# Second product of a feed-forward as Strassen's seven block products, in seven of eight tiles

### Which function is being tuned?

```python
def ffn(x, W_fc, W_proj):                       # W_fc 4096x1024, W_proj 1024x4096
    h = square(relu(einsum('bsd,fd->bsf', x, W_fc)))
    y = einsum('bsf,df->bsd', h, W_proj)
    mem, n = 0, 0
    for _ in range(5):                          # y is the same in each step
        mem = 0.9 * mem + y - (mem > 1)
        n += mem > 1
    return n / 5

x = x + 0.5 * ffn(layernorm(x), W_fc, W_proj)
x = x + attention(layernorm(x))                 # causal, 16 heads of 64
x = x + 0.5 * ffn(layernorm(x), W_fc, W_proj)   # the change acts here
```

### What does the change do?

In tiles 1 to 7 of the second feed-forward the second product is computed by Strassen's identity. h of a tile (512 tokens by 4096) and W_proj (4096 by 1024) are cut in four blocks each: h by halves of 256 tokens and halves of 2048 features (`h4(a, b, q)`: token half a, feature half b, quarter q of the features), W_proj by feature half and output half (`b4(a, b, q)`). Seven products of blocks, each 32 matmuls of 128 tokens by 512 outputs, take the place of eight. VectorE makes five sums of weight blocks once, during tile 0: three in new buffers (`t4`), two in place of blocks of W_proj. In each tile it makes five sums of h blocks (three in `s`, two in place), combines the seven products in three float32 buffers `y`, and counts spikes on 1024 columns (two groups of 128 tokens) at a time, from SBUF. ScalarE copies two of the products from PSUM.

The new buffers take the place of most of W_fc, so from tile 1 on it is streamed from DRAM in 16 blocks of 512 KB a tile through a ring of four. The normalised input has one buffer instead of two. Relu goes to a float32 buffer and the square is taken from it. W_fc is laid out in DRAM in 16 blocks rather than 8. The first feed-forward keeps its order of work; its functions are split off from those of the second.

Memory:

```diff
         f3 = dict(wfc=[f3w[j] for j in range(8)], wpr=[f3p[j] for j in range(8)],
-                  h=sb(ph, "f3h", [128, 32 * TOK], BF16),
-                  lnt=[f3l0, sb(ph, "f3lnt1", [128, 8 * TOK], BF16)],
-                  xr=[sb(ph, f"f3xr{i}", [128, D], F32) for i in range(3)],
-                  cnt=[sb(ph, f"f3cnt{i}", [128, 512], BF16) for i in range(2)])
+                  r=[sb(ph, f"f3r{i}", [128, 512], F32) for i in range(2)],
+                  h=sb(ph, "f3h", [128, 32 * TOK], BF16), lnt=f3l,
+                  s=sb(ph, "f3s", [128, 16 * 256], BF16),
+                  xr=[sb(ph, f"f3xr{i}", [128, 1024], F32) for i in range(3)],
+                  y=[sb(ph, f"f3y{i}", [128, 1024], F32) for i in range(3)],
+                  cnt=sb(ph, "f3cnt", [128, 1024], BF16))
+    with ExitStack() as ph:
+
+        sb(ph, "f3ring", [128, 8192], BF16)
+        f3t = [[sb(ph, f"f3t{m}{i}", [128, 4096], BF16) for i in range(2)] for m in range(3)]
 
 
     const_in, dve_step, eps_set = sem("const_in"), sem("dve_step"), sem("eps_set")
     identb_in, turn_mm, turn_out = sem("identb_in"), sem("turn_mm"), sem("turn_out")
     x0_in = [sem(f"x0_in{i}") for i in range(3)]
```

TensorE:

```diff
+    def ffn3_pe(pe):
+        t, f = f3, FS[1]
+        h, wpr = t["h"], t["wpr"]
+
+        def g1(i, lo, hi):
+            if lo == 0:
+                pe.wait_ge(f["lnt_in"][0], 16 * (i + 1))
+                if i >= 2:
+                    pe.wait_ge(f["m_copy"], 2 * (i - 1))
+            for fk in range(lo, hi):
+                u = 16 * (i - 1) + fk // 2
+                if i == 0 and fk % 4 == 0:
+                    pe.wait_ge(f["wf_in"][fk // 4], 16)
+                elif i and fk % 2 == 0:
+                    pe.wait_ge(f["ring_in"][u % 4], 16 * (u // 4 + 1))
+                if 32 * i + fk >= 4:
+                    pe.wait_ge(f["h_relu"], 32 * i + fk - 3)
+                if i >= 2 and fk == 2:
+                    pe.wait_ge(f["m_read"], 8 * (i - 2) + 7)
+                for dk in range(8):
+                    if i == 0:
+                        w = wfc_of(t, fk, dk)
+                    else:
+                        c = (u % 2) * 2048 + dk * 256 + (fk % 2) * 128
+                        w = t["wfc"][u % 4 // 2][:, c:c + 128]
+                    x = pe.matmul(PB[fk % 4], w, t["lnt"][:, dk * TOK:(dk + 1) * TOK], start=dk == 0, stop=dk == 7)
+                x.then_inc(f["h_psum"], 1)
+
+        g1(0, 0, 16)
+        for _ in fill_pe(pe, NT):
+            pass
+        g1(0, 16, 32)
+        pe.wait_ge(AS["f_out"], DVE_UPTO[-1])
+        for k, (a, b) in enumerate(QUARTER):
+            if k >= 2:
+                pe.wait_ge(f["y_read"], k - 1)
+            for r in range(2):
+                for fk in range(32):
+                    if k == 0 and r == 0:
+                        if fk % 4 == 0:
+                            pe.wait_ge(f["wp_in"][fk // 4], 16)
+                        pe.wait_ge(f["h_done"], fk + 1)
+                    x = pe.matmul(PB[4 + 2 * (k % 2) + r],
+                                  h[:, fk * TOK + a * 256 + r * 128:fk * TOK + a * 256 + (r + 1) * 128],
+                                  wpr[fk // 4][:, (fk % 4) * 1024 + b * 512:(fk % 4) * 1024 + (b + 1) * 512],
+                                  start=fk == 0, stop=fk == 31)
+            x.then_inc(f["y_psum"], 1)
+
+        def product(bank, left, right, first, last, done):
+            for c in range(4):
+                for r in range(2):
+                    x = pe.matmul(PW[bank][:, r * 512:(r + 1) * 512], left[:, c, r * 128:(r + 1) * 128], right[:, c, :],
+                                  start=first and c == 0, stop=last and c == 3)
+            x.then_inc(done, 1)
+
+        for i in range(1, NT):
+            g1(i, 0, 32)
+            made, read = 12 * (i - 1), 8 * (i - 1)
+
+            if i == 1:
+                pe.wait_ge(f["t_made"], 20)
+                pe.wait_ge(f["y_read"], 4)
+            else:
+                pe.wait_ge(f["m_read"], read - 2)
+            pe.wait_ge(f["h_done"], 32 * i + 16)
+            for q in range(4):
+                product(2, h4(0, 0, q), t4(0, q), q == 0, q == 3, f["m_psum"])
+
+            pe.wait_ge(f["h_relu"], 32 * i + 32)
+            for q in range(4):
+                pe.wait_ge(f["s_made"], made + q + 1)
+                product(1, s4(q), b4(1, 1, q), q == 0, q == 3, f["s_used"])
+
+            if i > 1:
+                pe.wait_ge(f["m_read"], read)
+            for q in range(4):
+                pe.wait_ge(f["s_made"], made + 4 + q + 1)
+                product(3, s4(q), t4(1, q), q == 0, q == 3, f["s_used"])
+
+            pe.wait_ge(f["h_done"], 32 * i + 32)
+            for q in range(4):
+                product(0, h4(1, 1, q), t4(2, q), q == 0, q == 3, f["m_psum"])
+
+            pe.wait_ge(f["m_copy"], 2 * i - 1)
+            for q in range(4):
+                pe.wait_ge(f["s_made"], made + 8 + q + 1)
+                product(2, s4(q), b4(0, 0, q), q == 0, q == 3, f["s_used"])
+
+            pe.wait_ge(f["m_read"], read + 3)
+            for q in range(4):
+                pe.wait_ge(f["s_placed"], 8 * (i - 1) + q + 1)
+                product(1, h4(0, 1, q), b4(1, 0, q), q == 0, q == 3, f["m_psum"])
+
+            pe.wait_ge(f["m_read"], read + 4)
+            for q in range(4):
+                pe.wait_ge(f["s_placed"], 8 * (i - 1) + 4 + q + 1)
+                product(3, h4(1, 0, q), b4(0, 1, q), q == 0, q == 3, f["m_psum"])
```

ScalarE and VectorE:

```diff
+    QUARTER = ((0, 1), (1, 0), (0, 0), (1, 1))
+
+    def h4(a, b, q):
+        return c3(f3["h"], 32)[:, 16 * b + 4 * q:16 * b + 4 * q + 4, 256 * a:256 * a + 256]
+
+    def s4(q):
+        return c3(f3["s"], 16)[:, 4 * q:4 * q + 4, :]
+
+    def b4(a, b, q):
+        return c3(f3["wpr"][4 * a + q], 4)[:, :, 512 * b:512 * b + 512]
+
+    def t4(m, q):
+        return c3(f3t[m][q // 2], 8)[:, 4 * (q % 2):4 * (q % 2) + 4, :]
...
+    def ffn3_act(a):
+        t, f = f3, FS[1]
+
+        def square(n):
+            a.wait_ge(f["h_relu"], n + 1)
+            a.activation(t["h"][:, (n % 32) * TOK:(n % 32 + 1) * TOK], t["r"][n % 2][:], AF.Square
+                         ).then_inc(f["h_done"], 1)
+
+        for i in range(NT):
+            for fk in range(32):
+                n = 32 * i + fk
+                a.wait_ge(f["h_psum"], n + 1)
+                if n >= 2:
+                    a.wait_ge(f["h_done"], n - 1)
+                a.activation(t["r"][n % 2][:], PB[fk % 4], AF.Relu).then_inc(f["h_relu"], 1)
+                if fk:
+                    square(n - 1)
+                if i == 0 and fk == 15:
+                    for j in range(4):
+                        ln_rstd(a, 2, 4 * (NT - 1) + j)
+            square(32 * i + 31)
+            if i:
+                a.wait_ge(f["m_psum"], 16 * (i - 1) + 4)
+                a.wait_ge(f["x_new"], 4 * i)
+                a.copy(t["y"][2][:], PW[2][:]).then_inc(f["m_copy"], 1)
+                a.wait_ge(f["m_psum"], 16 * (i - 1) + 8)
+                a.copy(t["y"][1][:], PW[0][:]).then_inc(f["m_copy"], 1)
+
+    def ffn3_dve(v, st):
+        t, f = f3, FS[1]
+        wpr, cnt = t["wpr"], t["cnt"]
+        y0, y1, y2 = t["y"]
+
+        def spikes(n, y, done):
+
+            if n:
+                v.wait_ge(f["x_new"], n)
+            st.inc(v.tensor_scalar(cnt[:], y, SPIKE[0], None, OP.is_gt))
+            for k in range(1, 5):
+                v.wait_ge(dve_step, st.n)
+                x = v.scalar_tensor_tensor(cnt[:], y, SPIKE[k], cnt[:], OP.is_gt, OP.add)
+                if k < 4 or done is None:
+                    st.inc(x)
+                else:
+                    x.then_inc(done, 1)
+            if done is None:
+                v.wait_ge(dve_step, st.n)
+            else:
+                v.wait_ge(done, n + 1)
+            v.wait_ge(f["xr_in"][n % 3], 16 * (n // 3 + 1))
+            xr = t["xr"][n % 3]
+            v.scalar_tensor_tensor(xr[:], cnt[:], 0.1, xr[:], OP.mult, OP.add).then_inc(f["x_new"], 1)
+
+        def combine(n, out, x, bank, op):
+            v.tensor_tensor(out[:], x[:], PW[bank][:], op).then_inc(f["m_read"], 1)
+            v.wait_ge(f["m_read"], n)
+
+        def weights(m, q):
+            if m < 3:
+                out = t4(m, q)
+                x, y, op = ((b4(0, 1, q), b4(1, 1, q), OP.subtract), (b4(0, 0, q), b4(1, 1, q), OP.add),
+                            (b4(1, 0, q), b4(0, 0, q), OP.subtract))[m]
+            else:
+                out, y, op = ((b4(1, 0, q), b4(1, 1, q), OP.add), (b4(0, 1, q), b4(0, 0, q), OP.add))[m - 3]
+                x = out
+            v.tensor_tensor(out, x, y, op).then_inc(f["t_made"], 1)
+
+        v.wait_ge(f["h_psum"], 32)
+        for k in range(4):
+            v.wait_ge(f["y_psum"], k + 1)
+            spikes(k, PW[2 + k % 2][:], f["y_read"])
+            if k < 3:
+                if k == 0:
+                    for j in range(8):
+                        v.wait_ge(f["wp_in"][j], 16)
+                for q in range(4):
+                    weights(k, q)
```

(185 more changed lines are left out.)

38 lines of the change are left out of this document (23 added, 15 removed).

### What did one profiled run look like?

One profiled execution on the slowest core, in us unless ns is written; L12 is line 12 of the kernel. 1 busy time (PEld: TensorE's weight loads), 2 busy tenths in 40 slices (PEclk: granted clock), 3 DMA queues, 4 the chain that ended last, 5 costly groups with the idle time before them and its releaser, 6 DMA issues.

```text
span 2931.6 us, 39992 instructions; the slowest of 8 cores (2912.8 to 2931.6 us)
## 1 busy us (share of the span) xinstructions
PE 2792.1 (95%) x13056; PEld 1171.8 (40%) x13056; DVE 1176.0 (40%) x2019; ACT 1268.2 (43%) x1929; POOL 373.7 (13%) x511
## 2 busy tenths in 40 slices
PE   7999999999998989999998999898899999999998
PEld 3444444444443333333333333223344444444443
DVE  2165535535515346352546645233224224224224
ACT  4153253253241335667763567784241341341340
POOL 1000001001000132222223222221000000000000
PEclk9999999999999999999999999999899999999999
DMA  9743236346234445352436534323602112112010
GB/s 179 125 116 108 90 112 174 94 135 166 58 89 134 135 126 154 96 159 66 148 91 183 163 105 131 115 69 100 205 37 72 37 37 72 31 41 72 15 44 36
DMA packets 176772, 302.14 MB, mean 103 GB/s; under 512 B 109056, under 2 KB 109088, under 8 KB 166208
## 3 DMA queue, kind: packets, MB, share of 16 engines
q1 hardware_dynamic: 139920, 174.12, 20.5%
q0 software_dynamic: 36656, 125.48, 16.1%
HBM read 217.24 MB, written 92.54 MB: 106 GB/s over the span
## 4 chain that ended last, share of the span: by engine, by line
PE 81%; DMA 10%; DVE 3%; issue 3%; ACT 2%; POOL 1%; SPq 0%; DVEq 0%; ACTq 0%; POOLq 0%
PE pw L382 28%; PE pw L417 27%; PE pw L795 8%; PE pw L704 7%; PE pw L771 5%; PE pw L713 3%; PE pw L723 2%; DMA f1wfc<-wfc 2%; DMA aden<-au 2%; ACT ae L861 2%; DMA f1wpr<-wpr 2%; DMA f3wpr<-wprb 1%; DMA arb<-den 1%; DMA den<-arcp 1%; DMA awqk<-wkb 1%
## 5 line engine op out<-in xcount | busy, mean ns | idle before, releaser
L861 ACT ACTIVATE ae<-pw,anegc 128x1024 bf16<-128x1024 f32 (+3 forms) x640 | 615.4, 989 | 351.9 <-PE pw L771 243.3
L417 PE MATMUL pw<-f1lnt,f1wfc 128*128 128x512 bf16 x2048 | 448.5, 381 | 8.8 <-DMA f1wfc<-wfc 6.7
L417 PE MATMUL pw<-f3lnt,f3wfc 128*128 128x512 bf16 x2048 | 446.4, 381 | 9.9 <-ACT f3h L487 9.9
L382 PE MATMUL pw<-f3wpr,f3h 128*128 128x512 bf16 x2048 | 447.7, 381 | 6.3 <-DMA f3wpr<-wprb 6.3
L382 PE MATMUL pw<-f1wpr,f1h 128*128 128x512 bf16 x2048 | 443.5, 379 | 1.4 <-DMA f1wpr<-wpr 1.4
L487 ACT ACTIVATE f3h<-pw 128x512 bf16<-128x512 f32 x256 | 152.8, 597 | 554.6 <-PE pw L417 554.6
L795 PE MATMUL pw<-ae,av 128*65 128x512 bf16 (+3 forms) x1280 | 345.9, 360 | 9.2 <-DVE ae L993 8.5
L417 PEld LDWEIGHTS pw<-f3lnt,f3wfc 128*128 128x128 bf16 x2048 | 200.9, 98 | 253.9 <-issue 14.0
L417 PEld LDWEIGHTS pw<-f1lnt,f1wfc 128*128 128x128 bf16 x2048 | 200.9, 98 | 253.2 <-issue 15.9
L382 PEld LDWEIGHTS pw<-f3wpr,f3h 128*128 128x128 bf16 x2048 | 201.1, 98 | 251.5 <-issue 12.8
L382 PEld LDWEIGHTS pw<-f1wpr,f1h 128*128 128x128 bf16 x2048 | 200.3, 98 | 243.3 <-issue 1.9
(11 more groups left out here) (86 smaller groups left out, 1754.5 us busy)
## 6 DMA issues: line engine op xcount, KB each, us to landing
x<-f1xr POOLq DMA_DIRECT2D x32, 512.0 KB, 3.2
awqk<-wqb SPq DMA_DIRECT2D x64, 256.0 KB, 2.7
awqk<-wkb SPq DMA_DIRECT2D x64, 256.0 KB, 2.9
awb<-wvb SPq DMA_DIRECT2D x16, 1024.0 KB, 7.1
awb<-wob SPq DMA_DIRECT2D x16, 1024.0 KB, 6.8
ax<-x SPq DMA_DIRECT2D x32, 512.0 KB, 4.9
arb<-den POOLq DMA_DIRECT2D x64, 256.0 KB, 4.0
x<-ax SPq DMA_DIRECT2D x32, 512.0 KB, 3.2
```

The lines of the kernel that those rows point to most:

```text
L382: x = pe.matmul(PB[bank], h[:, fk * TOK + j * 128:fk * TOK + (j + 1) * 128], wpr[fk // 4][:, (fk % 4) * 1024 + hf * 512:(fk % 4) * 1024 + ...
L417: x = pe.matmul(PB[fk % 4], wfc[fk // 4][:, dk * 512 + (fk % 4) * 128:dk * 512 + (fk % 4 + 1) * 128], lnt[:, dk * TOK:(dk + 1) * TOK], sta ...
L861: a.activation(c3(ae[n % 4], 2)[:, :, u0:512], c3(PW[n % 2], 2)[:, :, u0:512], AF.Exp, bias=a_negc[w % 2][:, p:p + 1], scale=0.125).then_i ...
```

### How fast was the old version?

| | |
|---|---|
| median of 3 runs | 2927.43 us |
| the profiled execution's own time (span of its slowest core) | 2931.6 us |
| spans of the 8 cores | 2912.8 to 2931.6 us |
| TensorE (PE) matmul busy | 2792.1 us, 95% |
| VectorE (DVE) busy | 1176.0 us, 40% |
| ScalarE (ACT) busy | 1268.2 us, 43% |
| granted TensorE clock, 2240 to 2890 us | 1.00 |
| DMA traffic of the core in the last eight slices (of 40) | 15 to 72 GB/s |

### What did the forecast say?

The prediction took TensorE to bound the kernel where the change acts: 2927.4 us, less 48.4 for fewer matmuls, plus 11.5 for a longer end and 1.5 for small waits, gives 2892 us, range 2884 to 2908.

### Faster or slower?

Change in run time: -1.3%.

The kernel took 2894.74 us, the median of its executions, against 2929.23 us before, measured beside it: ratio 0.9868, 95% interval 0.9844 to 0.9893, which is 31 to 46 us less. Measured again later, the ratio was 0.9842 (0.9767 to 0.9917). (Executions in which a die ran at a lower clock are left out of the ratios.)

The account below looks back on a forecast made before the run.

Parts of the forecast that it names:

- direction: Whole kernel: predicted faster than before, chance 0.93, against 0.02 for the same and 0.05 for slower.
- main term: Second products of seven of eight tiles: 7 x 32 fewer matmuls at 0.2159 us each remove 48.4 us.
- TensorE bounds, and 224 matmuls replace 256 at the same spacing, worth 48.4 us.: TensorE's chain in seven of eight tiles: 7 x 32 x 0.2159 us removed, products with nothing between them.
- VectorE stays just off the path.: Each tile: added VectorE work of 56 us in 103.6 us, with TensorE stalls of at most 1 us a tile.
- 56 us of its work a tile: VectorE per tile: four spike counts 30 us, eight combinations 10 us, twenty sums 16 us.
- 1.5 us to spare: Each tile: third set of sums and third combination each come about 1.5 us before TensorE needs them.
- The allowance of 1.5 us for small waits: Added to the forecast time of the whole kernel: 1.5 us for small waits.
- The stream of W_fc keeps up.: Streamed weights: 512 KB every 3.45 us, asked for some 10 us ahead, landing in 4.9 us, several possibly in flight.
- The way to a slower kernel: Streamed loads one after another at 4.9 us: last blocks some 10 us late, about 74 us in all, 2966 us.
- The end, from the last matmul on, gets 11.5 us longer.: After the last matmul: a 1.3 us combination and two 1024-column counts, 15 us, replace one 4.8 us count.

### Why was the prediction right, and where it missed?

The forecast was 2892 us, 35 us less than before; 2894.74 was measured, and its direction and main term held.

**TensorE bounds, and 224 matmuls replace 256 at the same spacing, worth 48.4 us.** Exact, and the main cause of the outcome: each second product of tiles 1 to 7 fell from 55.25 to 48.35 us. With the plain eight products put back and the sums of h, the combinations and ScalarE's copies left out, but the streamed W_fc, its layout, the float32 square and the transfers kept, a core needed 40.1 us more from tile 1 to the end: the 48.3 us, less an end that is 8.3 us shorter. Over that stretch it was 1.1 us below the kernel before, and in total at 0.9967 of it (0.9910 to 1.0024); what surrounds the identity thus explains almost none of the gain.

**VectorE stays just off the path.** Right. The forecast had 56 us of its work a tile, and 1.5 us to spare both at the third set of sums of h, which TensorE's fifth product reads, and at the third combination, which frees a bank for the sixth; the trace shows 50 us, and 2.0 and 3.3 us. The 6 us are 3 in the counts, whose first comparison takes 0.69 us from SBUF and not 1.22, and 3 in the sums, 0.69 us each where 0.82 was estimated from narrower ones. (1.22 us is 1.76 times 692 ns, where the forecast wrote 1.77; nothing hangs on it.) With 5.2 us of extra sums put ahead of the third set, TensorE stalled 3.0 to 3.3 us in each of seven tiles. VectorE was 46% busy over the kernel and still 2 us from costing time. The allowance of 1.5 us for small waits was not needed: TensorE did not wait once from tile 1 on.

**The stream of W_fc keeps up.** Right: a block of 512 KB landed in 4.0 us (median; 6.4 at most) with one asked for every 3.45 us, so loads overlap, and the first product kept its 55.25 us. The way to a slower kernel, loads one after another at 4.9 us, did not come about.

**The end, from the last matmul on, gets 11.5 us longer.** This is the step that missed: 7.1 us was measured, 21.2 against 14.1. Its VectorE part was right, 16.4 us against 4.8. The sum left everything behind the last VectorE instruction as it was, though the change also alters the form of the residual transfers, from whole rows of 1024 columns to pieces of 2 x 512. With that, GpSimd's last DRAIN, which comes behind the landing of the last store, fell from 5.54 to 0.80 us. With whole rows put back in the changed kernel it was 5.54 again, and the end 25.7 us; with pieces in the kernel before it was 0.72, and the end 9.5 us. Why the form matters is open. The DRAIN has no line in the views that the prediction read, but the 8.8 us behind the start of the last store's issue stood there.

**The total.** The fixed part, tile 1 to the end, fell from 787.6 to 746.4 us on every core: 41.2 us, or 0.986 of the time before, between the 0.9842 and 0.9868 measured. The terms gave 35.4, too little by 4.4 us at the end and by the 1.5 us for waits that did not come. The forecast of 35 was closer to the difference of the medians (34.5 us) than its terms deserve: what precedes tile 1 varies by tens of microseconds from core to core and execution to execution, before and after alike. That agreement is luck.

### What carries over to other kernels?

On a path that is all matmuls at full spacing, fewer matmuls are worth their exact number, provided that the engine that makes the operands is followed in order of time and not by its busy share. Count what follows the last matmul, down to the end of the program and not only to the last busy instruction: with the last tile back on plain products, 6.9 us were lost in the product and 8.3 won at the end, so here the identity, which moves work behind the last product, pays in every tile but the last. And compare a kernel's fixed stretch core by core, since the stretch ahead of it scattered by more than some of the terms.

### What did the runs show of the hardware?

- GpSimd's last DRAIN took 5.54 us when its queue moved the residual as whole rows of 128x1024 float32, and 0.72 to 0.80 us when it moved pieces of 2 x 512 columns of two row blocks, in 8 of 8 cores of each kernel; an issue cost 0.53 us for whole rows and 0.71 to 0.73 us for the pieces.
- A stall of TensorE of 3.0 to 3.3 us was followed by a stretch at the lower clock in some tiles and not in others of the same core (five of seven on seven cores, three of seven on one), at 1.5 to 1.7 us each.
- A stream of 512 KB every 3.45 us on each of eight cores, for 55 us of every 104, left TensorE's spacing at 0.216 us.
